# Graph attention in two layers: one PSUM sum per sign and unit, another place for it, and joined operations for both signs

## The diff under test

The four sums of a sign and unit become one operation over all four banks; only the last unit's negative sum stays in two parts, three banks and one. The sum of the positive sign moves behind the next unit's first mask pass, and that of the negative sign behind VectorE's own sign of group 2. TensorE waits once, for the whole sum, instead of bank by bank. The weighting of V's features and the first combine step handle both signs in one operation each.

```diff
@@ sweep (TensorE)
-                    if g == 0 and i % BANK_TILES == 0 and not (isinstance(u, int) and u == 0):
-                        pe.wait_ge(reduced, u * (2 * BANKS) + (k * BANKS + b + 1 - 2 * BANKS))
+                    if g == 0 and i == 0 and u:
+                        pe.wait_ge(reduced, 2 * u + k - 1)
                         pe.nop(nofuse=True)
...
-                    if g == GROUPS - 1 and i % BANK_TILES == BANK_TILES - 1 and i < HT - 1:
-                        ins.then_inc(bank_done, 1)
+                    if u == UNITS - 1 and k == 1 and g == GROUPS - 1 and i == HT - BANK_TILES - 1:
+                        ins.then_inc(banks_done, 1)
@@ v_weighted (VectorE)
-                for k in range(2):
-                    ins = dve.tensor_tensor(work[:, b % 2, k], src, w[k].to_broadcast([P, VB, HW]), ALU.mult)
-                ins.then_inc(v_f32, 1)
+                hs = slice(h, h + 1) if isinstance(h, int) else ds(h, 1)
+                src = hfeat[:, t:t + VB, hs, :].rearrange("p t a w -> p a t w").to_broadcast([P, 2, VB, HW])
+                w = bd[:, t:t + VB, :, hs].rearrange("p t k a -> p k t a").to_broadcast([P, 2, VB, HW])
+                dve.tensor_tensor(work[:, b % 2], src, w, ALU.mult).then_inc(v_f32, 1)
@@ reduce_banks (VectorE)
+            def sum_parts(k, first, end):
+
+                return dve.tensor_reduce(R[:, k, first * BANK_TILES:end * BANK_TILES].rearrange("p (b t) c -> p b t c", t=BANK_TILES),
+                                         ps[:, BANKS * k + first:BANKS * k + end, 0:BANK_TILES * 3 * HW]
+                                         .rearrange("p b (t s c) -> p b t c s", t=BANK_TILES, s=3), X_AXIS, ALU.add)
...
-                for b in range(BANKS):
-                    if b < BANKS - 1:
-                        dve.wait_ge(bank_done, u * (2 * BANKS - 2) + (k * (BANKS - 1) + b + 1))
-                    else:
-                        dve.wait_ge(group_done if k else pos_done, u * GROUPS + GROUPS)
-                    dve.tensor_reduce(R[:, k, b * BANK_TILES:(b + 1) * BANK_TILES],
-                                      ps[:, BANKS * k + b, 0:BANK_TILES * 3 * HW].rearrange("p (t k c) -> p t c k", t=BANK_TILES, k=3),
-                                      X_AXIS, ALU.add).then_inc(reduced, 1)
+                if isinstance(u, int) and u == UNITS - 1 and k == 1:
+                    dve.wait_ge(banks_done, 1)
+                    sum_parts(k, 0, BANKS - 1)
+                    dve.wait_ge(group_done, u * GROUPS + GROUPS)
+                    sum_parts(k, BANKS - 1, BANKS).then_inc(reduced, 1)
+                else:
+                    dve.wait_ge(group_done if k else pos_done, u * GROUPS + GROUPS)
+                    sum_parts(k, 0, BANKS).then_inc(reduced, 1)
@@ combine, step 0 (VectorE)
-                    for k in range(2):
-                        ins = dve.tensor_tensor(R[:, k], R[:, k], AC[:, k, rows, hs].to_broadcast([P, HT, HW]), ALU.mult)
+                    ins = dve.tensor_tensor(R, R, AC[:, :, rows, hs].to_broadcast([P, 2, HT, HW]), ALU.mult)
@@ unit (VectorE)
+                    if not (begun and g < 2):
+                        mask_pass(h, c, g)
                     if g == 0 and not (isinstance(u, int) and u == 0):
                         reduce_banks(*before(h, c), 0)
-                    if not (begun and g < 2):
-                        mask_pass(h, c, g)
                     for hook in early.get(g, ()):
                         hook()
...
                         sign(*after(h, c), 0)
+                    if g == 1 and not (isinstance(u, int) and u == 0):
+                        reduce_banks(*before(h, c), 1)
                     if g:
                         negative_pass(h, c, g - 1)
@@ early_hooks
-                hooks = {1: [lambda: reduce_banks(*before(h, c), 1)]}
+                hooks = {}
```

More of the change, by code:

```diff
@@ L193, in build @@
         signs, own_signs, masks, negs = sem("signs"), sem("own_signs"), sem("masks"), sem("negs")
-        pos_done, group_done, bank_done, reduced = sem("pos_done"), sem("group_done"), sem("bank_done"), sem("reduced")
+        pos_done, group_done, banks_done, reduced = sem("pos_done"), sem("group_done"), sem("banks_done"), sem("reduced")
         h_summed, h_mean_ps, h_mean_set = sem("h_summed"), sem("h_mean_ps"), sem("h_mean_set")
@@ L897, in v_weighted @@
                     dve.wait_ge(v_ready, h * VBATCHES + (b - 1))
-                if isinstance(h, int):
-                    src = hfeat[:, t:t + VB, h, :]
-                    w = [bd[:, t:t + VB, k, h:h + 1] for k in range(2)]
-                else:
-                    src = hfeat[:, t:t + VB, ds(h, 1), :].rearrange("p t a w -> p t (a w)")
-                    w = [bd[:, t:t + VB, k, ds(h, 1)] for k in range(2)]
-                for k in range(2):
-                    ins = dve.tensor_tensor(work[:, b % 2, k], src, w[k].to_broadcast([P, VB, HW]), ALU.mult)
-                ins.then_inc(v_f32, 1)
+                hs = slice(h, h + 1) if isinstance(h, int) else ds(h, 1)
+                src = hfeat[:, t:t + VB, hs, :].rearrange("p t a w -> p a t w").to_broadcast([P, 2, VB, HW])
+                w = bd[:, t:t + VB, :, hs].rearrange("p t k a -> p k t a").to_broadcast([P, 2, VB, HW])
+                dve.tensor_tensor(work[:, b % 2], src, w, ALU.mult).then_inc(v_f32, 1)
             def v_remainder(h, b):
@@ L938, in combine @@
                 else:
-                    dve.wait_ge(reduced, u * (2 * BANKS) + 2 * BANKS)
+                    dve.wait_ge(reduced, 2 * u + 2)
                 if step == 0:
-                    for k in range(2):
-                        ins = dve.tensor_tensor(R[:, k], R[:, k], AC[:, k, rows, hs].to_broadcast([P, HT, HW]), ALU.mult)
+                    ins = dve.tensor_tensor(R, R, AC[:, :, rows, hs].to_broadcast([P, 2, HT, HW]), ALU.mult)
                 elif step == 1:
@@ L1039, in last_positive @@
                 u, rows = UNITS - 1, slice(HT, T)
-                dve.wait_ge(reduced, u * (2 * BANKS) + BANKS)
+                dve.wait_ge(reduced, 2 * u + 1)
                 dve.tensor_tensor(R[:, 0], R[:, 0], AC[:, 0, rows, H - 1:H].to_broadcast([P, HT, HW]), ALU.mult)
```

## The computation

```python
h = (x @ W).reshape(N, H, D)
si = jnp.einsum('nhd,d->nh', h, a1)
sj = jnp.einsum('nhd,d->nh', h, a2)
e = si[:, :, None] + sj.T[None, :, :]
e = jnp.where(e > 0, e, ALPHA * e)
mask = adj[:, None, :] > 0
e = jnp.where(mask, e, NEG_INF)
attn = jax.nn.softmax(e, axis=-1)
out = jnp.einsum('nhm,mhd->nhd', attn, h).reshape(N, H * D)
...
return gamma * (out - mu) * jax.lax.rsqrt(var + LN_EPS) + beta
```

## Where the time went without the edit

| | |
|---|---|
| median of 3 runs | 664.06 us |
| profiled execution | 661.57 us, span 659.7 us |
| TensorE matmul busy | 580.4 us (88%) |
| VectorE busy | 591.8 us (90%) |
| ScalarE busy | 471.7 us (72%) |
| four-bank sum's operations, L926 | 34.1 us, 64 operations, mean 566 ns |
| mean granted TensorE clock | 0.969 |

### One profiled run, no edit

The page is one execution under the profiler, slowest core; times in us unless marked ns, Lnnn a source line. Parts: engine busy times, 40 slices in busy tenths (PEclk is TensorE's granted clock), DMA queues, the critical chain, the costliest instruction groups (busy, mean ns, idle before and its releaser), DMA issues.

```text
span 659.7 us, 22103 instructions
## 1 busy us (share of the span) xinstructions
PE 580.4 (88%) x9440; PEld 500.6 (76%) x9440; DVE 591.8 (90%) x1027; ACT 471.7 (72%) x502; POOL 58.9 (9%) x107
## 2 busy tenths in 40 slices
PE   1769999999959949999988999988999988999940
PEld 1736666666636629999988999988989988999940
DVE  5898988888858568899999999999989999999997
ACT  3452222222214669999999999999999999999743
POOL 0001333322223330000000000000000000000000
PEclk9999999999989978999999999999999999999985
DMA  8992799999994003020020030020040030030004
GB/s 285 376 408 113 261 413 409 411 411 409 411 331 171 13 15 66 3 67 3 3 67 2 3 67 3 2 67 3 2 67 3 3 66 3 3 115 3 2 2 144
DMA packets 44121, 85.83 MB, mean 130 GB/s; under 512 B 3456, under 2 KB 25088, under 8 KB 44032
## 3 DMA queue, kind: packets, MB, share of 16 engines
q1 hardware_dynamic: 38704, 82.13, 34.9%
q10 hardware_dynamic: 5328, 2.36, 1.3%
HBM read 80.22 MB, written 4.26 MB: 128 GB/s over the span
## 4 chain that ended last, share of the span: by engine, by line
PE 42%; DVE 28%; DMA 14%; issue 12%; DVEq 3%; ACT 0%; ACTq 0%
PE ps L634 28%; DMA arena<-in_adj 13%; PE ps L581 12%; DVE arena L799 6%; DVE arena L809 6%; DVE arena L963 2%; DVE mask L687 2%; DMA mask<-in_b_fc 1%; DVE arena L926 1%; DVE arena L942 1%; DVE arena L905 1%; DVE stats L1013 1%; DVEq L1033 1%; PE ps L551 1%; DVE arena L914 1%
## 5 line engine op out<-in xcount | busy, mean ns | idle before, releaser
L634 PE MATMUL ps<-arena 128*128 128x99 bf16 x8192 | 371.4, 208 | 17.3 <-DVE arena L809 9.3
L634 PEld LDWEIGHTS ps<-arena 128*128 128x128 fp8e4 x8192 | 368.3, 97 | 20.5 <-issue 20.1
L394 ACT ACTIVATE arena<-arena,sj 128x2048 int8<-128x2048 f32 x192 | 366.8, 1990 | 4.3 <-PE ps L634 4.2
L581 PE MATMUL ps<-arena,mask 128*128 128x388 bf16 x1024 | 179.6, 329 | 5.4 <-DVE arena L780 2.8
L581 PEld LDWEIGHTS ps<-arena,mask 128*128 128x128 fp8e4 x1024 | 99.8, 98 | 70.0 <-issue 7.9
L809 DVE SCALAR_TENSOR_TENSOR arena<-arena,mask 128x2048 uint32<-128x2048 uint32 x64 | 146.2, 2285 | 4.0 <-ACT arena L394 4.0
L687 DVE TENSOR_SCALAR mask<-arena 128x1024 int8<-128x1024 int32 x108 | 76.5, 711 | 17.5 <-DMA arena<-in_adj 16.8
L963 DVE TENSOR_SCALAR arena<-arena 128x2048 uint32<-128x2048 uint32 x64 | 78.1, 1221 | 2.1 <-PE ps L634 2.1
L405 ACT ACTIVATE arena<-arena,mv 128x128 f32<-128x128 f32 x32 | 12.9, 402 | 92.3 <-DVE mv L833 92.2
L799 DVE TENSOR_SCALAR arena<-arena 128x2048 int8<-128x2048 f32 x62 | 78.7, 1270 | 0.0
L926 DVE TENSOR_REDUCE arena<-ps 128x132 f32<-128x396 f32 x64 | 34.1, 566 | 3.6 <-PE ps L634 1.0
(11 more groups left out here) (116 smaller groups left out, 339.4 us busy)
## 6 DMA issues: line engine op xcount, KB each, us to landing
arena<-in_adj SPq DMA_DIRECT2D x108, 512.0 KB, 9.6
mask<-in_adj SPq DMA_DIRECT2D x5, 2048.0 KB, 22.1
arena<-si_rows SPq DMA_DIRECT2D x8, 1024.0 KB, 9.2
hfeat<-in_x SPq DMA_DIRECT2D x4, 512.0 KB, 5.8
x_rows<-arena ACTq DMA_DIRECT2D x32, 64.0 KB, 5.6
arena<-x_rows SPq DMA_DIRECT2D x5, 256.0 KB, 5.4
out_rows<-arena SPq DMA_DIRECT2D x5, 256.0 KB, 2.0
late<-x_rows SPq DMA_DIRECT2D x3, 256.0 KB, 3.4
```

Of the source, the lines that this page charges most:

```text
L394: act.activation(slots[g % SLOTS][:, :, j, :].bitcast(I8), sib[c].rearrange("p (t i) -> p t i", t=HT), ACT.Sign, bias=bias).then_inc(signs, 1)
L581: ins = pe.matmul(acc[s][:, 0:G_COLS], mask[:, t, j, :].bitcast(FP8), G[:, j, :], start=(j == 0), stop=(j == T - 1))
L634: ins = pe.matmul(ps[:, BANKS * k + b, at:at + 3 * HW], slots[g % SLOTS][:, i, j, :].bitcast(FP8), V[:, g * GT + j, k, :], start=(g == 0 a ...
```

## A guess before measuring

VectorE was taken to hold TensorE, and TensorE ScalarE, the next limit. Joined sums (about 7 us) and signs (some 2) free about 9 us of VectorE, of which 4 count: 664.06 - 4 = about 660.1 us, range 657.8 to 662.8.

## On the chip

About level: a run takes 0.48% less time than it did.

The changed kernel takes 660.79 us (median of 7 runs, 658.54 to 662.55) where the kernel before takes 664.06 us: a ratio of 0.9952, 95% interval 0.9929 to 0.9974, so 3.3 us faster. The profiled execution has a span of 658.8 us against 659.7. The two spans differ by less than the medians do, because the sweeps of the second layer start later in the changed kernel's trace, at 250.88 instead of 248.35 us. The first layer in front of them is the same in all kernels here, and in the eight traces of this document it ends such that the sweeps start between 248.2 and 250.9 us.

A forecast was written before the change was run, and what follows sets the result against it.

The forecast's parts named there:

- the mask pass no longer stands behind the first sum: VectorE at unit hand-overs: the new order helps because the mask pass comes before the first sum; no size given.
- 0.46 us each, about 7 us over 16 sums: VectorE's sums: one over four banks takes 1.80 us where four took 4 x 0.566 = 2.26 us.
- the 0.155 us: VectorE: cost per operation besides 1.04 ns per element, from operations of 264 (427 ns) and 528 elements (701 ns).
- The second sum meets a TensorE that has already finished: VectorE's second sum of a unit, in the new order: TensorE is already done when it comes; no size given.
- The sum ends no later: TensorE waits for all four banks, yet the sum ends no later behind the last negative pass than before.
- The joined signs: VectorE, 16 V batches and 7 combines: joining the two signs saves about 0.1 us in each, some 2 us.
- ScalarE has only its 4.2 us of idle time to give back before it sets the pace alone: ScalarE in the sweeps: as next limit it keeps part of VectorE's 9 us from the end; 4 us counted.
- the 9 us: VectorE in all: work given up, about 7 us from joined sums and some 2 us from joined signs.
- The strongest way to the other side: Single sum reads PSUM slower, keeps TensorE from first bank at 15 hand-overs, 0.2 us each: about 667 us; slower 0.04.
- The end: Last sums stay as long: one waits for the whole positive sweep, the other keeps two pieces.

## Looking back

### Why the prediction's time was right and its reason was not

**The total.** 660.1 us was forecast in a range of 657.8 to 662.8, and 660.79 us was measured. The sign and the size were right, but the sum behind them was not: it gave the joined sums 7 us, where joining them costs time, gave the new places, which bring the gain, no number, and took off 5 us for a limit of ScalarE that did not bind. That the total fits is luck.

**The main cause.** The gain comes from the new places of the sums. With the places alone changed, and the sums still in four pieces, the kernel took 661.36 us against 664.28 (ratio 0.9945), within its interval the ratio of the whole change (0.9952). At the old place a sum often followed on the heels of the sweep that fills its banks. Of the seven sums of the positive sign that a next unit follows, four took 2.47 to 2.63 us in their four pieces, partly waiting for TensorE, with the mask pass for TensorE's next sweep behind them; those of the negative sign mostly took 2.28 us. Behind the mask pass the positive ones find the banks full and take 2.00 us, and at their new place almost all negative ones do so too. Over fourteen sums VectorE's time at them, waits included, fell from 33.8 to 29.2 us; 1.1 us of that went into a new wait for signs, and the time from TensorE's first sweep to the end of its last fell by about the rest, from 386.17 to 382.80 us. The prediction named the new order as a help ("the mask pass no longer stands behind the first sum") and gave it no price. This term, put at nothing, is the main one.

**The step that failed: "0.46 us each, about 7 us over 16 sums".** The prediction multiplied the mean duration of one piece, 0.566 us, by four. Pieces that wait for nothing overlap: four take 1.99 us in the timeline, and the joined one 1.80 us. A join saves 0.2 us, and 16 of them about 3 us. Even that is not won. Joined at the old place, the sum can start only when its last bank is done: VectorE waits 19.1 us at 11 sums, and the kernel takes 673.92 us, 9.6 us more than before. At the new place the join still costs 1.3 us of the time from the first sweep to the last: 382.72 us with joined sums, 381.43 us with four pieces.

The Trainium skill, in Vector Engine (DVE) Microarchitecture Reference, "5.2 Measured stream behaviour on trn2", gives about 75 ns per instruction after queue overlap, beside 1.04 ns per column. By that, an estimate, three instructions fewer save 0.22 us; the traces here agree with 0.2 us (1.99 against 1.80). The Trainium skill's page VectorE: DVE Perf Modes, "Side-by-side: where the cycles go for N=2048 bf16", has some 150 cycles of init and decode for one operation (0.156 us at the 0.96 GHz given there), and the 0.155 us worked out from single durations is of that kind: right for one operation's length, too much for one in a row of them.

**"The second sum meets a TensorE that has already finished" was wrong.** In the changed kernel VectorE waits for TensorE at all seven second sums, those of the negative sign, 0.32 to 1.51 us each and 4.5 us in all. **"The sum ends no later"**, the reason for giving TensorE's single wait no cost, failed too. At one hand-over the first sum ended 2.5 us behind the end of the last negative pass before the change and 4.0 us behind it after. TensorE waits 4.0 us at four hand-overs for the joined sum, and 0.3 us in all with the sums in four pieces at the new places. There, one of the second sums takes 2.12 us where the joined one waits 0.85 and then takes 1.81.

**The joined signs** were forecast at 0.1 us each for 16 V batches and 7 combines, some 2 us. Two operations in a row became one that is 0.07 us shorter, from 1.32 to 1.25 us in the combine and from 0.77 to 0.70 us in a V batch; for the 12 batches and 7 combines in the sweeps this makes 1.3 us. Between the kernel with only the places changed and the one with the signs joined as well, the time from first sweep to last fell by 1.4 us (382.80 to 381.43), though pauses of TensorE that have no visible cause differ by 2.2 us between these two traces. The term was right in kind and a little too high.

**"ScalarE has only its 4.2 us of idle time to give back before it sets the pace alone"** was the step that cut 9 us to 4. Its wait did fall from 4.2 to 1.0 us. But with 13.7 us of sign writing taken from ScalarE the changed kernel was no faster: 663.09 us against 662.67 of the kernel before. TensorE had one extra pause of 3.05 us there, and the sweeps behind it took 327.93 us, where the same sweeps of the changed kernel took 327.84. ScalarE looks full because it runs ahead into free slots; with less to write it only waited longer for TensorE, 15.7 us, and it does not hold the others. It is the next limit, not the present one: with 15 us less for VectorE the kernel took 656.71 us, only 4.1 us under the changed one, and VectorE waited 18.1 us for signs; with both engines relieved it took 653.19 us. Nor were the 4.2 us a cap: 656.71 us is 7.6 us under the kernel before, 664.28 us beside it. So the 9 us were not held back by ScalarE. They were never there. In the time from the first sweep to the end of the last, the new places bring 3.4 us, the joined signs 1.4 and the joined sums -1.3, which makes the 3.45 us by which the changed kernel is shorter.

**The strongest way to the other side** had two parts. That the joined sum keeps TensorE from the first bank was right: the join costs 1.3 us at the new place, where 15 times 0.2 us had been named, and is outweighed by the places. That it reads PSUM at a slower pace was wrong: the pace of 1.04 ns per element held in the longer pattern, (1802 - 566) / (1584 - 396) ns. The end was also right: 25.2 us behind the last sweep, before and after.

### What to carry to other kernels

Read the cost of a short operation in a row of them from start to start in the timeline, and not as its mean duration times the count. Joining operations that follow a producer piece by piece takes away their overlap with the producer: here it cost 9.6 us where the sum came right behind the sweep that fills its banks, and 1.3 us at a later place. Look first at whether such operations wait inside, and try moving them behind work that the other engine needs sooner. An engine that is full in a stretch is shown to set the pace only when relieving it makes the kernel faster.

### What the runs showed of the hardware

Four waitless sums of 396 PSUM elements took 1.99 us where their durations add up to 2.26: neighbours overlap by about 0.09 us. A chain that starts and releases bank by bank beat one operation with 0.2 us less work, by 1.3 us of the sweeps in all.

TensorE had single pauses of 0.5 to 3.05 us behind nothing that the profile shows ("issue"). Some of their places are fixed. All eight traces have one of 2.48 or 2.49 us right before the first sweep. In the third quarter of the sweeps seven of the eight traces have one of 0.47 to 1.62 us at the same place in TensorE's work: behind the 767th matmul after the same hand-over in the three kernels whose sums are in four pieces, and behind the 780th in the four with joined sums at the new place. The pause of 3.05 us comes behind the 945th matmul of the sweeps in both kernels with shorter signs, and in no other. It lengthens the way to the sweep behind it by 2.4 us against the changed kernel (57.26 us from the first sweep against 54.88). This can account for most of the difference between the ratio 1.000 with less sign work and 0.9952 of the changed kernel, some 3.2 us. What causes the pauses was not tried and stays open.
